# Which queue stores and loads the turned context slots in a two-layer gated cross-attention kernel

### Which function is being tuned?

```python
x = x + tanh(g_xattn[0]) * L0_xattn(layernorm(x), ctx, mask)
    # scores = x @ ctx.T * scale; masked out -> -1e30; softmax; @ ctx
x = x + tanh(g_ffn[0]) * L0_ffn(layernorm(x), ...)
x = x + tanh(g_xattn[1]) * L1_xattn(layernorm(x), ..., K_mem=ctx, V_mem=ctx, clip_k=54)
    # Q = x @ W_q.T; scores = coef * Q @ ctx.T; below the 54th greatest -> -inf; softmax; @ ctx; @ W_o.T
x = x + tanh(g_ffn[1]) * L1_ffn(layernorm(x), ...)
```

### Which lines change?

The stores of T leave SP's list and stand in ScalarE's: `store_turned(t + 1)` comes in step t right behind the emptied probabilities and ahead of the exponential. T has four buffers in the first attention (`NT_`), so the wait of ScalarE ahead of filling one is for the store of four batches before. In the clipped attention `load_turned(0)` is ScalarE's first instruction, and `load_turned(t + 2)` stands between the second and the third copy of the scores of batch t + 1. SP keeps the context loads alone, in the order of the batches.

```diff
-            NCR = 6
+            NCR, NT_ = 6, 4
...
-                T = [sb(f"T{n}", [P, KD, W]) for n in range(3)]
+                T = [sb(f"T{n}", [P, KD, W]) for n in range(NT_)]
...
-                    def store_turned(b):
-                        sp.wait_ge(ring_free, filled("k", b, KD - 1))
-                        sp.dma_start(turned_dram[b], T[b % 3][:].rearrange("p k w -> p (k w)")).then_inc(t_out[b % 3], 16)
...
-                        if b == NCR - 1:
-                            store_turned(0)
-                            store_turned(1)
-                        elif b >= NCR:
-                            store_turned(b - 4)
...
-                    for b in range(B - 4, B):
-                        store_turned(b)
...
+                    def store_turned(b):
+                        act.wait_ge(ring_free, filled("k", b, KD - 1))
+                        act.dma_start(turned_dram[b], T[b % NT_][:].rearrange("p k w -> p (k w)")).then_inc(t_out[b % NT_], 16)
...
                             empty("p", t, 0, PT[t % 2][:], SLOTS * S)
                         if 0 <= t + 1 < B:
+                            store_turned(t + 1)
+                        if 0 <= t + 1 < B:
                             act.wait_ge(neg_max, t + 2)
...
-                            if t + 2 >= 3:
-                                act.wait_ge(t_out[(t + 2) % 3], 16 * ((t + 2) // 3))
+                            if t + 2 >= NT_:
+                                act.wait_ge(t_out[(t + 2) % NT_], 16 * ((t + 2) // NT_))
...
-                    load_turned(0)
                     load_places(sp, PLACES, places_in)
-                    for b in range(2, NCR):
+                    for b in range(2, B):
                         load(b)
-                    load_turned(1)
-                    for t in range(B):
-                        if t + 2 < B:
-                            load_turned(t + 2)
-                        if NCR <= t + 4 < B:
-                            load(t + 4)
...
+                    def load_turned(b):
+
+                        if b:
+                            act.wait_ge(scores_full, 3 * b)
+                        act.dma_start(T[:, :, 0:SLOTS * P], turned_dram[b].rearrange("p (k w) -> p k w", k=KD)).then_inc(t_in, 16)
+                    load_turned(0)
...
                             for n, (c0, w) in enumerate(SCOLS):
                                 act.wait_ge(scores_full, 3 * (t + 1) + n + 1)
+                                if n == len(SCOLS) - 1 and t + 2 < B:
+                                    load_turned(t + 2)
                                 act.copy(SC[(t + 1) % NSC][0:S, c0:c0 + w], SP[n][0:S, 0:w]).then_inc(scores_copied, 1)
```

More of the change, by code:

```diff
@@ L186, in attend_picked @@
                 places_ready, places_out = sig("places_ready"), sig("places_out")
-                t_out = [sig(f"t_out{n}") for n in range(3)]
+                t_out = [sig(f"t_out{n}") for n in range(NT_)]
                 place_t, wide_ready, wide_t, scalars = sig("place_t"), sig("wide_ready"), sig("wide_t"), sig("scalars")
@@ L253, in _ @@
                             sp.dma_start(places_dram, place_all[:]).then_inc(places_out, 16)
-                    for b in range(B - 4, B):
-                        store_turned(b)
-                    for n in range(3):
-                        sp.wait_ge(t_out[n], 16 * len(range(n, B, 3)))
+                    for n in range(NT_):
+                        sp.wait_ge(t_out[n], 16 * len(range(n, B, NT_)))
                     sp.wait_ge(places_out, 16)
@@ L324, in scores @@
                         for k in range(KD):
-                            pe.matmul(SP[b % 2][0:S, SKIP:W], XT[b % 2][:, k, :], T[b % 3][:, k, SKIP:W], start=k == 0, stop=False)
+                            pe.matmul(SP[b % 2][0:S, SKIP:W], XT[b % 2][:, k, :], T[b % NT_][:, k, SKIP:W], start=k == 0, stop=False)
                         pe.matmul(SP[b % 2][0:S, SKIP:W], pick_row[:, cols(b, S)], picked_bias[:, SKIP:W], start=False, stop=True).then_inc(scores_full, 1)
@@ L389, in _ @@
                             empty("x", t + 2, 0, XT[t % 2][:], KD * S, scale=float(D) ** -0.5)
-                            if t + 2 >= 3:
-                                act.wait_ge(t_out[(t + 2) % 3], 16 * ((t + 2) // 3))
+                            if t + 2 >= NT_:
+                                act.wait_ge(t_out[(t + 2) % NT_], 16 * ((t + 2) // NT_))
                             for k in range(KD):
-                                empty("k", t + 2, k, T[(t + 2) % 3][:, k:k + 1, :], W)
+                                empty("k", t + 2, k, T[(t + 2) % NT_][:, k:k + 1, :], W)
                 @blk.vector
@@ L1313, in _ @@
                 def _(sp):
[L1314 to L1317, removed]
                     def load(b):
```

### What does the profiler show before the change?

The page is one execution under the profiler, slowest core; times in us unless marked ns, Lnnn a source line. Parts: engine busy times, 40 slices in busy tenths (PEclk is TensorE's granted clock), DMA queues, the critical chain, the costliest instruction groups (busy, mean ns, idle before and its releaser), DMA issues. The chain is left out here.

```text
span 1570.0 us, 28351 instructions
## 1 busy us (share of the span) xinstructions
PE 1368.3 (87%) x7858; PEld 1082.7 (69%) x7858; DVE 913.3 (58%) x3111; ACT 660.9 (42%) x1413; POOL 400.6 (26%) x419
## 2 busy tenths in 40 slices
PE   4799949999979999899935999989999999869998
PEld 2466638898966777577723767766677667659998
DVE  4354436556543634342244788877788777746664
ACT  2344424454523444334423445444444445315553
POOL 3001024665740000000073344334433341120000
PEclk9899979999999999999977999999999999979999
DMA  5555643343436333433353444544554444100001
GB/s 140 181 194 192 211 142 106 90 117 91 119 122 192 111 102 104 144 114 111 96 152 108 129 129 147 157 147 129 149 155 147 129 129 132 44 2 11 22 22 32
DMA packets 163698, 186.64 MB, mean 119 GB/s; under 512 B 23707, under 2 KB 142990, under 8 KB 163534
## 3 DMA queue, kind: packets, MB, share of 16 engines
q1 hardware_dynamic: 147022, 157.57, 32.8%
q0 software_dynamic: 16512, 27.14, 6.3%
HBM read 130.87 MB, written 53.70 MB: 118 GB/s over the span
## 5 line engine op out<-in xcount | busy, mean ns | idle before, releaser
L1391 PE MATMUL a1c_S<-a1c_T,a1c_Q 128*100 128x482 f32 (+1 forms) x384 | 189.6, 650 | 60.0 <-issue 58.3
L1344 POOL DMA_INDIRECT a1c_GY<-rows_y,POS x128 | 142.4, 1113 | 354.1 <-POOLq L2298 317.3
L1433 PE MATMUL a1c_O<-a1c_PT,a1c_CR 128*128 128x100 f32 x1536 | 189.7, 275 | 0.0
L1433 PEld LDWEIGHTS a1c_O<-a1c_PT,a1c_CR 128*128 128x128 f32 x1536 | 182.2, 193 | 1.3 <-ACT a1c_PT L1474 1.3
L1391 PEld LDWEIGHTS a1c_S<-a1c_T,a1c_Q 128*100 128x100 f32 x384 | 70.6, 192 | 157.7 <-issue 157.0
L2398 PE MATMUL e_GU<-WG,e_XT 128*128 x460 | 158.7, 468 | 3.4 <-ACT e_XT L2461 2.9
L2554 DVE TENSOR_TENSOR e_HS<-e_HS,e_GU 128x176 f32<-128x176 f32 x115 | 38.8, 337 | 184.9 <-ACT e_HS L2466 184.9
L1356 POOL TENSOR_SCALAR a1c_sure<-a1c_left,a1c_fin,gains 100x1 f32<-100x1 f32 x32 | 61.1, 1911 | 325.1 <-DVE a1c_fin L1624 325.1
L1586 DVE TENSOR_TENSOR a1c_F<-a1c_SC 100x736 f32<-100x736 f32 x64 | 58.5, 916 | 118.9 <-ACT a1c_SC L1494 114.4
L2415 PE MATMUL e_Y<-WD,e_HT 88*128 x460 | 119.9, 383 | 0.0
L1885 POOL DMA_INDIRECT rows_x<-m_XROW,POS x96 | 98.3, 1024 | 74.2 <-DVE m_XROW L2187 46.8
(11 more groups left out here) (348 smaller groups left out, 3173.9 us busy)
## 6 DMA issues: line engine op xcount, KB each, us to landing
a1c_CR<-in_ctx_dram SPq DMA_DIRECT2D x384, 128.0 KB
p_CR<-in_ctx_dram SPq DMA_DIRECT2D x128, 128.0 KB, 2.1
turned_dram<-p_T SPq DMA_DIRECT2D x32, 512.0 KB, 3.2
a1c_T<-turned_dram SPq DMA_DIRECT2D x32, 512.0 KB, 4.7
e_XR<-rows_x SPq DMA_DIRECT2D x115, 136.0 KB, 2.1
rows_y<-e_YO SPq DMA_DIRECT2D x115, 128.0 KB, 1.7
a1c_CR<-_ffn_expert_gate_up_dram SPq DMA_DIRECT2D x16, 352.0 KB
out_dram<-XN SPq DMA_DIRECT2D x16, 200.0 KB
```

Of the source, the lines that this page charges most:

```text
L1344: pool.indirect_dma_start(GY[b % FLY][0:S, k, :], None, rows_y, bass.IndirectOffsetOnAxis(POS[0:S, b * TOP_EXPERTS + k:b * TOP_EXPERTS + k ...
L1391: last = pe.matmul(SP[n][0:S, 0:w], Q[:, k, :], T[:, k, SKIP + c0:SKIP + c0 + w], start=k == 0, stop=k == KD - 1)
L1433: last = pe.matmul(OB[:, k * S:(k + 1) * S], CR[b % NCR][:, c, k * P:(k + 1) * P], PT[:, c, :], start=c == 0, stop=c == MC - 1)
```

### How long did it take before?

| | |
|---|---|
| three runs | 1569.7, 1571.92 (median), 1578.83 us |
| the profiled execution | 1572.1 us, its span 1570.0 us |
| mean granted TensorE clock | 0.945 |
| first attention, 60.80 to 210.00 us | PE busy 140.17 us, ACT 63.10, granted clock 1.00 |
| clipped attention, 823.70 to 1385.00 us | PE busy 497.27 us, DVE 433.60, ACT 250.17, granted clock 0.93 |
| issues of turned slots | 32 stores and 32 loads of 512 KB, all on SP's queue |

### Did it help?

The kernel now needs 4.2% less time.

The changed kernel takes 1507.39 us (median of four runs, 1504.32 to 1508.72) against 1572.76 us before (four runs, 1569.7 to 1578.83). The ratio is 0.9577, with a 95% interval of 0.9544 to 0.9610. The forecast was 1506 us, with a range of 1490 to 1546. The profiled execution took 1504.3 us, the fastest of the four; its span is 1502.2 us, 67.8 us less than before.

The account below looks back on a forecast made before the run. The prediction took late-issued transfers of T on SP, stalling both attentions, as the bound. Gains of 43.3 + 12.9 + 6.7 + 3.5 = 66.4 us off 1572.1 us gave 1505.7, say 1506 us, range 1490 to 1546.

Parts of the forecast that it names:

- The bound before: Clipped attention: TensorE's stall ahead of scores is a load of T issued 8.5 us late on SP, behind context loads.
- Clipped attention, steps: Clipped attention: steps fall from 17.3 to 16.01 us, the last four to 14.82; gain 43.3 us.
- Clipped attention, start: Clipped attention: first fold of batch 1 moves from 842.93 to 830.05, bound by the addition of gathered rows; gain 12.9 us.
- The 32 issues: Clipped attention: ScalarE's load issues cost nothing, hidden under the exponential and two copies; uncovered, up to 0.69 us a step.
- rival (a): Both attentions: ScalarE pays each issue in full; gains only 34.8 and 1.4 us, 1536 us; chance 0.14.
- First attention, steps: First attention: 26 steps take 133.4 us against 140.1, with 0.14 us a step lost to the issue; gain 6.7 us.
- the exponential "0.29 us late": First attention: the store's issue lasts until 58.84, so the exponential starts at about 59.02 instead of 58.73.
- First attention, start: First attention: ScalarE's wait for the first store goes; gain between nothing and 10.2 us, a third taken, 3.5 us.
- (b): Clipped attention: new TensorE waits bring 1.2 GHz into every other step; 15 pairs lose 40 us, 1546 us; chance 0.06.
- (c): Clipped attention: loads still land late, taking over 10.8 us on DMA engines shared with context loads; 1556 to 1572 us; chance 0.06.
- (d): Both attentions: every ScalarE issue takes 1.65 us uncovered, with later work queued behind it; 1592 us; chance 0.04.
- The rule against the step: First attention: sequencers lock one descriptor block in turn, adding up to 0.55 us an issue; loses the 6.7 us and 7 more.

Follow-up runs that it names:

- run with late loads: Changed kernel with the load of T on ScalarE moved behind the last copy into T of the step; 1535.5 us, ratio 0.9732.
- the stores alone: Kernel before with only the first attention's part changed (stores by ScalarE, four buffers), loads of T still on SP; 1562.2 us, ratio 0.9922.
- the run with the copies first: Changed kernel with the first two of three copies of scores ahead of the exponential on ScalarE; 1484.95 us, ratio 0.9425.
- the run with split issues: Changed kernel with every store of T issued as two DMAs and every load as four, all by ScalarE; 1531.94 us, ratio 0.9714.

### Why the prediction came out as it did

- **The bound before** was read rightly: a load of T late on SP. The run with the places read early shows it directly, with the load still on SP. The prediction named the context loads ahead of it; half of the time behind their wait, 6.6 us, were the reads of places, and to move these alone was enough.
- **Clipped attention, steps:** forecast 43.3 us, measured 42.85. The step is the undisturbed one of the kernel before, 16.01 us, as the rows of one good step had said.
- **Clipped attention, start:** forecast 12.9, measured 10.8. What is late next is what the prediction named, the addition of gathered rows; it came 2.2 us later than the shift of 15.1 us would put it. The step that failed is that the earlier loads of T cost the gathered rows nothing. The changed kernel issues the load for batch 2 at 808.80, and it takes until 815.40; in the run with late loads it is issued behind the addition:

```profile
813.63 0.72 DVE L1527 TENSOR_TENSOR a1c_GY<-a1c_GY 100x512 f32<-100x512 f32 x1 [4.42 <-DMA a1c_GY<-rows_y,POS]
814.14 0.53 ACTq L1468 DMA_DIRECT2D a1c_T<-turned_dram  x1
```

There the addition starts at 813.63 in place of 816.42, though the gathers and the context loads ahead of it are issued within 0.4 us of where they were. All traces agree: where the load for batch 2 is issued behind the addition (before, the stores alone, the early places, the late loads), the addition starts 15.3 to 16.9 us behind the first fold of batch 0; in the ten others, with the load ahead of it, 18.8 to 20.8 us. Through what the load delays the gather is not shown.

- **The 32 issues:** nothing in the clipped attention, as forecast; the gap ahead of the fold is still 1.96 us. Split in four, they cost only what outlasts the copies, so rival (a) falls there.
- **First attention, steps:** this term was mis-sized: 6.7 us forecast, 10.3 measured. The step of the working that failed is the exponential "0.29 us late". It took an issue of 0.54 us from SP's rows; on ScalarE it took 0.33 to 0.36 us and began 0.02 to 0.03 us behind the start of `p_PT`, so that it ended within its 0.5 us. The cover is just long enough: with two issues every further 0.46 us were paid.
- **First attention, start:** forecast a third of 10.2, measured 3.7. The chunks of batch 4 now bound, as the lower bound had it; they come about 3.3 us later than before (the last lands at 47.68, before at 44.40). The third was a choice between two bounds, so that it came within 0.2 us is luck. The prediction didn't name the 1.6 MB of x ahead of them, without which they are in time.
- **Rivals (b), (c), (d):** the scores keep 5.01 us from batch 3 on; the loads land 4.1 us after their issue (median; 6.6 us at most, at the start); issues took 0.33 to 0.61 us. None happened. The room of 0.2 us that (b) rested on was more: the 15.82 us of TensorE held waits for rings, and without them its step is 15.12 us in the run with the copies first. The restart behind an issue, some 0.15 us in the price of (a), took 0.05 to 0.10 us in the run with split issues.
- **The rule against the step** did not come true. Two issues of this kernel at the same time, ScalarE's at 99.48 (above) and SP's:

```profile
99.54 0.33 SPq L235 DMA_DIRECT2D p_CR<-in_ctx_dram  x1
```

```profile
100.79 0.55 SPq L235 DMA_DIRECT2D p_CR<-in_ctx_dram  x1
```

They overlap by 0.29 us, and neither takes longer than alone by more than 0.03 us. At the start one of ScalarE's runs wholly within a long one of SP:

```profile
35.54 1.34 SPq L235 DMA_DIRECT2D p_CR<-in_ctx_dram  x1
```

```profile
36.20 0.33 ACTq L362 DMA_DIRECT2D turned_dram<-p_T  x1
```

So between these two queues no turn-taking shows, and the price of 0.55 us on ScalarE did not come. SP's issues a little later take longer, 0.55 us above and up to 0.78 us in other steps past the start; SP has room for that, and why is not shown. The Trainium skill, "Perfetto Trace Analysis", section "DMA Instruction — HWDGE (DVE, Sync)", has two sequencers lock one block in turn; these rows don't agree with that.

The sum was 66.4 us off and the trace shows 67.8: the terms miss by -0.45, -2.1, +3.6 and +0.2, and +0.15 comes from stages outside. That the sum is closer than its terms is in part luck, as a miss of 3.6 and one of -2.1 cancel.

### What carries over to other kernels?

Look at what stands in front of a late transfer in its issuer's list before blaming the transfer: here twelve register reads behind a wait that they didn't need made nearly every second step stall, 43 us in all, and reading them early cured it as well as another queue did. A DMA issue on ScalarE was free here as long as it ended under the arithmetic already running, and was paid in full beyond that, so try it behind the longest instruction and unsplit. When the stall is gone, ask which of the new loop's waits still sit inside an engine's "own" time: moving two copies into an idle gap of ScalarE gave another 22 us.

### What did the runs show of the hardware?

- The issue of the same store took 0.43 us on SP in the median and 0.33 to 0.36 us on ScalarE; that of the same load 0.53 us in the median on either.
- ScalarE's sequencer ran ahead past two copies that had not started, and issued the load 0.84 us into an exponential of 1.50 us.
- Stalls of the same length were followed by scores at 2.4 GHz or partly at 1.2 GHz: 2.38 us with a granted clock of 1.00, 2.21 us with 0.77. What decides between them was not tried.
